# Alternating the two batch halves in the jobs and additions of an expert-choice feed-forward

### Which function is being tuned?

```python
def _L1_ffn_ref(x, Wg, bg, w1, b1, w2, b2, w3, b3):
    K = 64
    logits = jnp.einsum('bsd,de->bse', x, Wg) + bg
    probs = jax.nn.softmax(logits, axis=-2)            # over the 1024 tokens
    vals, idx = jax.lax.top_k(jnp.transpose(probs, (0, 2, 1)), K)
    tok = x[bidx, idx]                                 # 4 x 16 x 64 x 256
    h = jax.nn.relu(jnp.einsum('bekd,edo->beko', tok, w1) + b1b)
    h = jax.nn.relu(jnp.einsum('bekd,edo->beko', h, w2) + b2b)
    h = jnp.einsum('bekd,edo->beko', h, w3) + b3b
    return jnp.zeros((B, S, O), x.dtype).at[bidx, idx].add(h * vals[..., None])
...
x = x + _L1_ffn_ref(_layernorm(x, axis=-1), ...)
```

### What was edited?

The jobs no longer go half 0, then half 1: experts 0 to 11 of half 0 come alone, then experts 12 to 15 of both halves in turn, then experts 11 to 0 of half 1. The additions have an order of their own: 8 of half 0, then 8 times one of half 1 and one of half 0, then 8 of half 1; the fetches are spread over the additions in another way. Each half has 8 output buffers of its own. Weights have fifteen places, in on-chip memory that the second attention leaves free, so 17 loads take the place of 24. The logits of both token halves of a batch (partitions 0 to 31 and 32 to 63) are made and taken together, in two groups of 256 columns, for which the pairs of tiles come in the order 0, 2, 1, 3. The rounds of half 0 stand at every second step of the attention, the merge behind them one or two steps later, and its exponentials behind the attention. In the expert phase the logits and rounds of half 1 come two to three jobs earlier.

```diff
 class Choice:
+    PAIRS = (0, 2, 1, 3)
+    TILES = (0, 1, 4, 5, 2, 3, 6, 7)
...
-    def logits(self, pe, b, j, bank):
+    def logits(self, pe, b, g, bank):
+        pe.wait_ge(self.xT_copied, 4 * b + 2 * g + 2)
...
         for kd in range(KD):
-            mm = pe.matmul(bank[rows, (j % 2) * 2 * P:(j % 2 + 1) * 2 * P], self.pr.wg[:, kd, cols],
-                           self.pr.xT_pair[:, n % 2, bass.ts(kd, 2 * P)], start=(kd == 0), stop=(kd == KD - 1))
+            for half in range(2):
+                mm = pe.matmul(bank[self.ROWS * half:self.ROWS * (half + 1), bass.ts(g, 2 * P)], self.pr.wg[:, kd, cols],
+                               self.pr.xT_pair[:, half, bass.ts(kd, 2 * P)], start=(kd == 0), stop=(kd == KD - 1),
+                               skip_group_check=True)
...
-    CHOICE_ROUNDS = (50, 51, 53, 54, 56, 57, 59, 60) if choice else ()
-    SUMS_AT, WIDEN_AT, WIDE_AT, CHOOSE_AT, EXP_AT, FETCH_AT = (52, 61, 63, 64, 65, 65) if choice else (-1,) * 6
+    CHOICE_ROUNDS = (51, 53, 55, 57, 59, 61, 63, 64) if choice else ()
+    SUMS_AT, LAST_ROUND_AT, MERGE_AT = (54, 64, 65) if choice else (-1,) * 3
...
 class Experts:
-    OUT, EARLY = 8, 4
+    OUT, EARLY, ALONE = 8, 4, 12
+    JOBS = [(0, e) for e in range(ALONE)] + [(q, e) for e in range(ALONE, E1) for q in range(2)] + [(1, e) for e in reversed(range(ALONE))]
+    LOADS = [0, 1, 2, 3, 4, 10, 11, 12, 5, 6, 7, 8, 9, 13, 14, 15, 0]
...
-    TURN_AT, SUMS_AT, WIDE_AT, EXP_AT = 2, 6, 12, 13
-    ROUNDS_BEFORE = {3: (0, 1), 4: (2,), 5: (3, 4), 6: (5,), 7: (6, 7)}
-    LATE_FETCHES = 8
+    SUMS_AT, WIDE_AT, EXP_AT = 4, 9, 10
+    ROUNDS_BEFORE = {0: (0, 1), 1: (2,), 2: (3, 4), 3: (5,), 4: (6, 7)}
+    ADDS = [*range(8), 13, 8, 15, 9, 17, 10, 19, 11, 20, 12, 21, 14, 22, 16, 23, 18, *range(24, JOBS1)]
+    FETCHES = [[k] for k in (10, 11, 12)] + [[k, k + 1] for k in range(13, 23, 2)] + [[k] for k in range(23, JOBS1)]
...
-            for e in (5, 6, 7):
-                load_weights(e)
+            load_weights(8, 13)
             write_batch(LAST)
+            load_weights(13, 15)
             send_batch(LAST)
...
         def _(dve):
...
-                if k >= OUT:
-                    dve.wait_ge(ex.added[(k - OUT) // E1], 16 * ((k - OUT) % E1 + 1))
+                if n >= OUT:
+                    dve.wait_ge(ex.added[q], 16 * (n - OUT + 1))
...
         def _(pool):
             def add_out(k):
-                q, e = ex.job(k)
+                (q, e), n = ex.JOBS[k], ex.number(k)
                 pool.wait_ge(ex.y_ready, k + 1)
...
-                reach(pool, ex.added[q], 16 * (k % E1))
+                reach(pool, ex.added[q], 16 * n)
...
-            for k in range(JOBS1):
+            for n, k in enumerate(ADDS):
                 add_out(k)
-                if k + FETCHED1 < E1:
-                    ex.fetch(pool, k + FETCHED1)
-                if LATE_FETCHES <= k < LATE_FETCHES + E1 // 2:
-                    for n in range(2):
-                        ex.fetch(pool, E1 + 2 * (k - LATE_FETCHES) + n)
+                for later in FETCHES[n] if n < len(FETCHES) else ():
+                    ex.fetch(pool, later)
```

More of the change, by code:

```diff
@@ L118, in __init__ @@
         self.sb("weights", [P, 4 * WC0])
-        self.xT_hi, self.xT_lo = self.sb("xT_hi", [P, KD, S], F32R), self.sb("xT_lo", [P, KD, S], F32R)
+        with ExitStack() as over:
+            self.xT_hi, self.xT_lo = self.sb("xT_hi", [P, KD, S], F32R, over), self.sb("xT_lo", [P, KD, S], F32R, over)
+        with ExitStack() as over:
+            self.w1_x = self.sb("f1.w_x", [P, 2, WC1], F32, over)
+        self.sb("xT_place", [P, 2 * KD * S])
         pairs = [heads // 2 for heads in HEADS]
@@ L132, in __init__ @@
         self.sb("kv0_place", [P, 2 * pairs[0] * B * NC])
-        kv1 = [self.sb(f"{nm}1", [P, pairs[1], B * NC]) for nm in ("kT", "vT")]
+        with ExitStack() as over:
+            kv1 = [self.sb(f"{nm}1", [P, pairs[1], B * NC], F32, over) for nm in ("kT", "vT")]
+        with ExitStack() as over:
+            self.w1_kv = self.sb("f1.w_kv", [P, 3, WC1], F32, over)
+        self.sb("kv1_place", [P, 2 * pairs[1] * B * NC])
         self.kT, self.vT = zip(kv0, kv1)
@@ L417, in place_free, with normalise_act @@
             engine.wait_ge(self.turned, 4 * b)
-    def normalise_act(self, act, b, t):
-        pr, i = self.pr, b * NT + t
-        if t == 0:
+    def normalise_act(self, act, b, n):
+        pr, t = self.pr, self.TILES[n]
+        i = b * NT + t
+        if n == 0:
             act.wait_ge(self.shift_done, b + 1)
@@ L425, in normalise_act, with normalise_dve @@
                        bias=pr.shift[:, i:i + 1]).then_inc(self.xn_done, 1)
-    def normalise_dve(self, dve, b, t, rstd_done):
-        pr, i = self.pr, b * NT + t
-        if t == 0:
+    def normalise_dve(self, dve, b, n, rstd_done):
+        pr, t = self.pr, self.TILES[n]
+        i = b * NT + t
+        if n == 0:
             dve.wait_ge(rstd_done, b + 1)
@@ L440, in turn_pair @@
                 mm = pe.transpose(bank[:, (2 * kd + i) * P:(2 * kd + i + 1) * P],
-                                  self.pr.xn_rows[:, 2 * j + i, bass.ts(kd, P)], self.pr.ident[:])
+                                  self.pr.xn_rows[:, 2 * self.PAIRS[j] + i, bass.ts(kd, P)], self.pr.ident[:])
         mm.then_inc(self.turned, 1)
@@ L447, in copy_pair, with take @@
         if n >= 2:
-            act.wait_ge(self.logits_done, n - 1)
+            act.wait_ge(self.logits_done, n // 2)
         act.activation(self.pr.xT_pair[:, n % 2, :], bank, ACT.Copy).then_inc(self.xT_copied, 1)
-    def logits(self, pe, b, j, bank):
-        n = 4 * b + j
-        pe.wait_ge(self.xT_copied, n + 1)
-        if n == 0:
+    def logits(self, pe, b, g, bank):
+        pe.wait_ge(self.xT_copied, 4 * b + 2 * g + 2)
+        if b == g == 0:
             pe.wait_ge(self.pr.const_in, 48)
         cols = slice(0, 2 * E1) if b % 2 else slice(E1, 3 * E1)
-        rows = slice(self.ROWS * (j // 2), self.ROWS * (j // 2 + 1))
         for kd in range(KD):
-            mm = pe.matmul(bank[rows, (j % 2) * 2 * P:(j % 2 + 1) * 2 * P], self.pr.wg[:, kd, cols],
-                           self.pr.xT_pair[:, n % 2, bass.ts(kd, 2 * P)], start=(kd == 0), stop=(kd == KD - 1))
+            for half in range(2):
+                mm = pe.matmul(bank[self.ROWS * half:self.ROWS * (half + 1), bass.ts(g, 2 * P)], self.pr.wg[:, kd, cols],
+                               self.pr.xT_pair[:, half, bass.ts(kd, 2 * P)], start=(kd == 0), stop=(kd == KD - 1),
+                               skip_group_check=True)
         mm.then_inc(self.logits_done, 1)
[L465 to L469, removed]
+    def take(self, dve, b, g, bank):
+        lg, new = self.pr.lg[0:self.ALL, b // 2, bass.ts(g, 2 * P)], bank[0:self.ALL, bass.ts(g, 2 * P)]
+        dve.wait_ge(self.logits_done, 2 * b + g + 1)
         if b % 2:
-            dve.wait_ge(self.lg_taken, 2 * (b - 1) + half + 1)
-            ins = dve.tensor_tensor(lg, lg, bank[rows, :], ALU.add)
+            dve.wait_ge(self.lg_taken, 2 * (b - 1) + g + 1)
+            ins = dve.tensor_tensor(lg, lg, new, ALU.add)
         else:
-            ins = dve.tensor_scalar(lg, bank[rows, :], self.pr.bg[rows, 0:1], None, ALU.add)
+            ins = dve.tensor_scalar(lg, new, self.pr.bg[0:self.ALL, 0:1], None, ALU.add)
         ins.then_inc(self.lg_taken, 1)
@@ L982, in _ @@
                 if t in (5, NT + 1):
-                    pe.wait_ge(choice.xT_copied, 4 * b + (2 if t == 5 else 4))
-                    for j in (0, 1) if t == 5 else (2, 3):
-                        choice.logits(pe, b, j, pr.bank[MISC[0]])
+                    choice.logits(pe, b, t // 9, pr.bank[MISC[0]])
                 if t == 3:
@@ L999, in _ @@
                     route(1)
-                if s == WIDE_AT:
+                if s == MERGE_AT:
                     pe.wait_ge(choice.xT_copied, 4 * (B - 2) + 3)
@@ L1078, in _ @@
                         misc(*uses[s][0]["setup"])
[L1079 to L1084, removed]
                 b, t = choosing(s)
@@ L1092, in _ @@
                     choice.copy_pair(act, b, 3, pr.bank[MISC[0]])
+                if LAG_T <= s < UNITS + LAG_T:
+                    probT_copy(s - LAG_T)
+                if front and s - ROUTE_AT in (0, 1):
+                    route(2 * (s - ROUTE_AT))
+                if s < UNITS:
+                    exp(s)
                 if t in NORMALISED_AT:
@@ L1097, in _ @@
                     choice.sums(act, 0)
-                if s == WIDEN_AT:
+                if s == LAST_ROUND_AT:
                     choice.widen_values(act, 0)
-                if s == EXP_AT:
-                    choice.exponentials(act, 0)
                 if front and s == ROUTE_AT:
@@ L1229, in _ @@
                     choice.round(dve, 0, CHOICE_ROUNDS.index(s))
-                if s == WIDEN_AT:
+                if s == LAST_ROUND_AT:
                     choice.widen_rows(dve, 0)
-                if s == CHOOSE_AT:
+                if s == MERGE_AT:
```

(112 more changed lines are left out.)

6 lines of the change are left out of this document (4 added, 2 removed).

### Where does the old version spend its time?

How to read it: one execution, slowest core, us unless ns; L and a number is a source line. 1 busy time by engine, 2 the same in 40 slices (tenths; PEclk the granted TensorE clock), 3 DMA queues, 4 the chain that set the end, 5 groups by cost and what they waited for, 6 DMA issues and landing times.

```text
span 1116.2 us, 19967 instructions
## 1 busy us (share of the span) xinstructions
PE 1004.5 (90%) x7304; PEld 904.2 (81%) x7304; DVE 710.4 (64%) x1561; ACT 506.8 (45%) x1104; POOL 507.5 (45%) x559
## 2 busy tenths in 40 slices
PE   8899999799999999999997999999999988969710
PEld 5699988678899999999996999989988887869700
DVE  3688878866666766567446777767768886631100
ACT  4566657334433433334225566566565553424300
POOL 1577877691200110020002767756756657456432
PEclk9999999999999999999998999999999998989955
DMA  8000010202202022020100101001000034948522
GB/s 297 3 1 1 1 63 15 77 1 76 76 2 76 1 76 75 0 76 30 55 1 1 58 1 39 1 30 48 1 32 8 1 123 161 307 91 225 119 29 23
DMA packets 55655, 64.23 MB, mean 58 GB/s; under 512 B 5384, under 2 KB 51856, under 8 KB 55568
## 3 DMA queue, kind: packets, MB, share of 16 engines
q1 hardware_dynamic: 49424, 54.68, 14.7%
q0 software_dynamic: 6144, 8.39, 4.3%
HBM read 50.47 MB, written 12.58 MB: 56 GB/s over the span
## 4 chain that ended last, share of the span: by engine, by line
PE 60%; DMA 6%; DVE 6%; POOL 5%; issue 2%; ACT 2%; POOLq 0%; DVEq 0%; ACTq 0%
PE banks L1494 15%; PE banks L1477 14%; PE banks L914 9%; PE banks L936 8%; DMA out<-f1.yo,f1.rows 6%; PE banks L1891 3%; PE banks L926 2%; PE banks L749 2%; PE banks L757 1%; POOL f0.acc L1726 1%; POOL f0.scaled L1723 1%; PE banks L1901 1%; PE banks L461 1%; PE banks L924 1%; DVE f1.idx L490 1%
## 5 line engine op out<-in xcount | busy, mean ns | idle before, releaser
L1571 ACT ACTIVATE f0.hid<-banks,f0.b 128x512 f32<-128x512 f32 x128 | 87.9, 687 | 240.1 <-PE banks L1477 231.2
L1494 PE MATMUL banks<-f0.w_hi,f0.h_hi 128*128 128x256 f32 x512 | 146.8, 287 | 1.6 <-DVE f0.h_lo L1625 1.6
L1494 PE MATMUL banks<-f0.w_lo,f0.h_hi 128*128 128x256 f32 x512 | 144.1, 281 | 0.0
L1494 PE MATMUL banks<-f0.w_hi,f0.h_lo 128*128 128x256 f32 x512 | 143.9, 281 | 0.0
L1273 POOL TENSOR_TENSOR a1.pT_lo<-a1.pT,a1.pT_hi 128x640 fp32r<-128x640 f32 x64 | 100.3, 1568 | 79.2 <-ACT a1.pT L1035 79.2
L1623 DVE CAST f0.h_hi<-f0.hid 128x512 fp32r<-128x512 f32 x128 | 57.4, 448 | 118.3 <-ACT f0.hid L1571 117.8
L914 PE MATMUL banks<-g_hi,xT_hi 128*128 128x308 f32 x384 | 124.8, 325 | 2.1 <-DVE xT_lo L1118 1.3
L157 POOL TENSOR_TENSOR wait_carry<-one 128x1 f32<-128x1 f32 x35 | 7.8, 223 | 247.1 <-DVE f0.xn L1606 133.7
L914 PE MATMUL banks<-g_hi,xT_lo 128*128 128x308 f32 x384 | 118.9, 310 | 0.0
L914 PE MATMUL banks<-g_lo,xT_hi 128*128 128x308 f32 x384 | 118.5, 309 | 0.0
L1267 POOL TENSOR_TENSOR a1.en<-a1.ex,a1.rc 128x512 f32<-128x512 f32 (+1 forms) x128 | 88.3, 711 | 46.0 <-DVE a1.rc L1146 44.4
(11 more groups left out here) (228 smaller groups left out, 2768.7 us busy)
## 6 DMA issues: line engine op xcount, KB each, us to landing
f1.w<-f_w SPq DMA_DIRECT2D x72, 256.0 KB, 4.4
stage<-f_w SPq DMA_DIRECT2D x16, 1024.0 KB, 6.9
x_res<-x_in SPq DMA_DIRECT2D x4, 1024.0 KB, 12.3
out<-x_res SPq DMA_DIRECT2D x4, 1024.0 KB, 6.3
xn_rows<-f1.xn SPq DMA_DIRECT2D x4, 1024.0 KB, 5.2
stage<-a_wqT SPq DMA_DIRECT2D x1, 1024.0 KB, 5.7
stage<-a_wo SPq DMA_DIRECT2D x1, 1024.0 KB, 8.1
w_next<-a_wk SPq DMA_DIRECT2D x1, 768.0 KB, 6.5
```

The costliest lines, as they stand in the source:

```text
L1494: mm = pe.matmul(y_of(i, t), ht[:, i % RING, bass.ts(t, P)], w2_of(wt, j, f), start=(f == 0 and n == 0 and t % 2 == 0), stop=(f == FT - 1 ...
L1571: act.activation(hid[:, i % 2, :], h_bank[i % 2][:], ACT.Gelu, bias=b1[:, j, f:f + 1]).then_inc(gelu_done, 1)
```

### What were the times without the change?

| | us |
|---|---|
| median of 3 runs (1116.48 to 1120.25) | 1119.16 |
| the profiled execution, its own time | 1118.34 |
| its span in the profile | 1116.2 |
| TensorE busy (share 90%) | 1004.5 |
| VectorE busy | 710.4 |
| ScalarE busy | 506.8 |
| GpSimd busy | 507.5 |
| expert phase: first fetched rows on TensorE | 943.1 |
| first addition issued | 951.6 |
| last addition issued | 1106.7 |

### What was predicted before the run?

The prediction took the chain of additions, 4.5 us a link, to bound the tail; 24 links for 32, less a later start and a stall, ended at 1088 or 1089 against 1116.2, attention counted 2 us. Forecast 1089 us, range 1079 to 1101.

### Faster or slower?

New time over old: 0.9606, so faster.

The changed kernel took 1075.12 us (median of 4 runs, 1073.05 to 1076.28); the kernel before took 1119.5 us beside it (1116.48 to 1120.25). The ratio is 0.9606, with a 95% interval of 0.9583 to 0.963: 44.4 us less.

What follows compares the result with a forecast made beforehand.

Steps and rivals of the forecast that it cites:

- the alternation of the two halves: In the expert phase's additions: 24 dependent links in place of 32, 8 x 4.50 = 36 us at most.
- The forecast for the expert phase: Expert phase: last addition issued at 1079, end at 1088 or 1089 against 1116.2, 27 to 28 us less.
- an addition with a fetch: On GpSimd: nine additions each carry a fetch of 0.30 + 1.00 us beside 1.9 us, 3.2 us each, to 1031.
- each of the seven alternated without one: On GpSimd, after the additions with fetches: seven additions go at 2.25 us, to 1047.
- each link at the end: After the alternating additions: seven further links of 4.50 us put the last issue at 1079.
- behind the last issue: End of the kernel: 9.5 us follow the last addition.
- A stall that did not come: GpSimd stands about 6 us behind its fourth addition (974), because half 1's rows exist only near 981.
- The first addition did come later: Start of the additions: eight rounds before the fifth weighing, two before weighing 0, put it near 960, 9 us later.
- The step that failed: the attention: Second attention: eight rounds over more steps may recover some of TensorE's 6.5 us not busy between 850 and 900; counted 2 us.
- a risk: Before the first jobs: last batch's logits stall TensorE and GpSimd waits; needs 35 us, for 1125 us; slower 0.03.

### Why was the prediction wrong in size and right in its main step?

**The main cause, right.** The change gave 44.4 us (1119.5 to 1075.12 us), and the greater part is the alternation of the two halves. An addition to the output waits for the one before it of the same half; such a link takes about 4.5 us from issue to issue, and before there were 32 additions in one row. Alternating the halves takes eight links off that row. With the jobs and additions alone put back in order the kernel took 1104.96 us against 1075.12: 29.8 of the 44.4 us. The additions then spanned 146.1 us instead of 115.4. The forecast for the expert phase was 27 to 28 us, and it gave 29.5 (39.6 between first and last addition, less 10.2 in front of the first). Its details mostly held: 3.2 us for an addition with a fetch (measured 3.18), 2.25 us for each of the seven alternated without one (2.21), 4.5 us for each link at the end, 9.5 us behind the last issue (9.6).

**A part of that row that the forecast did not see.** It put the alternation at 8 x 4.5 = 36 us at most, with a row of 155 us for 31 links in hand; that is 5.0 us a link, and the 0.5 us went without a word. The order alone gave 30.7 us of the row. Another 8.9 us had gone with the additions still in order (155.0 to 146.1 us). In the kernel before, seven links took 6.1 to 7.4 us where the 16 DMA engines were nearly full (share 0.99 from 960 to 980 us, 1.07 from 1020 to 1040); with the additions in order the changed kernel has shares of 0.34 and 0.35 there and links of 4.5 to 4.6 us. Seven of 24 loads of weights are gone and the others come earlier. That this is why the row became shorter is read from the traces; no run takes it by itself.

The Trainium skill (DMA: Bandwidth & Descriptors, section "Anatomy of one DMA — SWDGE (gpsimd) path") puts most of the fixed time of such a transfer into waiting until the write is confirmed, and about 2.0 us as that fixed time. The trace agrees that the wait is mostly latency: from 1017 to 1033 us the two halves interleaved issued an addition every 2.2 us while each half kept its 4.5 us a link. From the start of an issue to the landing it is 3.6 to 3.9 us here; 1.55 us of that is GpSimd's own issue, which leaves 2.0 to 2.35 us, close to that figure. With the DMA engines full it was more: the first link took 7.7 us in the changed kernel (share 0.99 from 940 to 960 us).

**A stall that did not come.** The forecast had GpSimd stand some 6 us behind its fourth addition, waiting for the rows of half 1. In the trace the fourth addition is at 965.83 and the fifth at 970.38, a plain link. Counted from the first addition, the forecast had the fourth at 14 us and the rows of half 1 at 21. Measured, the fourth came at 16.8 us, because the first link took 7.7 us, and the transpose that makes those rows was done at 15.5 us (964.48). So one error paid for the other: 3 us more in the first link, 6 us of standing that fell away. The first addition did come later, as foreseen: 10.2 us, counted from the last step of the attention, for the 9 that were reckoned. That the expert phase came out within 2 us of its forecast is in part luck, since these misses and the 8.9 us above offset each other.

**The step that failed: the attention.** It was put at 2 us, for the eight rounds (each finds eight of the 64 tokens of every expert, on VectorE) spread over more steps. It gave 15.8 us: 322.00 to 306.23 us between the first and the last of its 64 units, one per token tile, group of heads and batch. That is the miss: with 15.8 in place of 2 us in the sum, the forecast of 1089 us becomes 1075. Two terms had no place in the sum, and one was mis-sized:

- Joint logits, left out. Making the logits of both token halves in turn lets neighbouring matmuls go to different output partitions, and eight take 0.99 us instead of 1.84. With the logits made half by half again the kernel took 1082.06 us, 6.9 more, and the attention 5.2 us more. The diff showed the interleaving, and the forecast spoke of the logits only as a risk. The Trainium skill (TensorE: Matmul & The Clock Gate, section "Part 3: Packing small matmuls — row/col tiling") says that matmuls narrower than the array can run concurrently when they take different column positions; the trace agrees, 0.99 against 1.84 us, short of a full half.
- Early copies, left out. ScalarE's copy of a turned pair stood behind the attention's own copies and exponential, and TensorE waited 0.83 us for it, once a batch; the change puts it in front of them. The description of the change does not name this move, nor do the parts of the diff shown with it. With the copies late again the kernel took 1080.84 us, 5.7 more; the attention took 3.3 us more. The forecast weighed VectorE's load and not ScalarE's order.
- Spread rounds, sized at 2 us. With the rounds alone back at neighbouring steps the attention took 4.1 us more and the kernel 3.7 us more (1078.79 us).

The four costs in time, 29.8 + 3.7 + 5.7 + 6.9 = 46.1 us, nearly make up the 44.4; with the runs of one kernel 2.5 to 5.3 us apart, no finer match can be asked for. In the attention they make 12.6 of 15.8 us. In its first 47 units the three account for all of the gain (5.6 of 5.5 us), so the other 3.2 us lie in the last stretch, beside the rounds, and have no run of their own. What the trace of before shows there is VectorE behind, TensorE idle for 1.97 and for 2.27 us, and the lower clock behind each of the two waits. These lines are from the timeline of the kernel before.

```profile
863.45 2.57 PE L757 MATMUL banks<-stage,vT 64*64 64x256 f32 x16 [1.97 <-DVE xT_lo L1118]
...
893.42 1.60 DVE L410 SCALAR_TENSOR_TENSOR shift<-mean,rstd 128x8 f32<-128x8 f32 x1
...
897.66 0.36 PE L936 MATMUL banks<-v_hi,a1.pT_hi 128*128 128x256 f32 x1 [2.27 <-DVE x_res L1154]
...
899.39 0.42 PE L936 MATMUL banks<-v_hi,a1.pT_hi 128*128 128x256 f32 x1
...
902.41 0.30 PE L914 MATMUL banks<-g_hi,xT_lo 128*128 128x308 f32 x1
```

From 898.76 to about 902.1 the matmuls start 0.21 to 0.26 us apart where 0.11 to 0.14 is usual: about half speed, 1.2 and not 2.4 GHz. Busy times by stretch of before, and then of the changed kernel, have it in the granted clock (third number from the end):

```profile
860.00:870.00 10.00, 8.03 (x53) 6.45 (x52) 7.66 (x18) 4.36 (x9) 4.90 (x6) 0.83 0.01 2
...
890.00:900.00 10.00, 6.97 (x52) 6.55 (x51) 9.72 (x17) 4.54 (x12) 6.04 (x8) 0.94 0.00 0
900.00:910.00 10.00, 10.00 (x76) 10.00 (x75) 8.35 (x16) 6.92 (x16) 6.01 (x7) 0.89 0.81 260
```

```profile
860.00:870.00 10.00, 9.99 (x84) 8.84 (x80) 8.06 (x16) 5.48 (x12) 7.06 (x8) 1.00 0.01 2
...
890.00:900.00 10.00, 10.00 (x82) 9.80 (x81) 8.85 (x18) 7.72 (x17) 7.37 (x9) 1.00 0.79 246
900.00:910.00 10.00, 10.00 (x81) 9.21 (x80) 9.17 (x19) 5.74 (x14) 6.31 (x7) 1.00 0.71 227
```

In the clock 1.00 is full speed; the changed kernel keeps it through these stretches, before lost it twice, each time behind a wait of 2 us for VectorE. Such a wait does not always bring it: with the rounds alone at their old steps TensorE waited 2.03 us at 857 to 859 and the clock stayed at 1.00 from 850 to 870, while with jobs, rounds and copies all put back it waited 1.96 us at the same place and the clock fell to 0.87 from 860 to 870. That the 3.2 us are this is read from the traces and not tried by itself.

**What came to nothing in sum.** Fifteen places for weights with 17 loads for 24, and the earlier logits of half 1: with the other three parts put back, first fetch to last addition took 171.6 us, against 171.5 before. The first addition came 8.9 us later behind the first fetch (25.4 against 16.5 us), and the row was 8.8 us shorter (146.2 against 155.0). The later start goes with the earlier logits and rounds, as the forecast said; the shorter row goes with emptier DMA engines. No run separates the two, and none tried the new order with eight places.

### What carries over to other kernels?

Where updates of one array must wait for each other, count the links and what one takes from issue to go-ahead; and look at what other transfers run beside them, since links here took up to 7.7 us where the DMA engines were full. Two independent rows interleaved run until the issuing engine is full, here 3.18 us for an addition with a fetch against 4.5. In a diff with one large idea, price the small moves too, by whose queue each instruction stands in: three of them cost 16.3 us when taken back one by one, over a third of this gain, mostly where TensorE's waits were under 1 us each or not waits at all but matmuls done one by one. To compare two traces, cut them at an instruction that recurs in both; the difference at each unit shows where each microsecond was won.

### What did the runs show that was not expected?

- Narrow matmuls that write to different groups of 32 partitions overlap: eight in 0.99 us, 1.84 us if neighbours write to the same group.
- A dependent addition took 4.4 to 4.7 us from issue to issue where the DMA engines were at most half busy and 6.1 to 7.7 us in most stretches where they were nearly full.
- A small VectorE operation sometimes takes about 1.5 us where its like takes 0.2 to 0.7. The same operation differs between kernels: the computation of the shift took 1.60 us in the third batch before and 0.16 us in the kernel with three parts put back; in that kernel and in the one with the old rounds a 128 x 8 operation at 879.6 to 879.9 us took 1.55 us. Before had two of them among its rounds, each at a time when VectorE set the pace. What makes them slow stays open.
